# Graph attention on one core: the first head's bound columns computed on VectorE, its bound row laid across ahead of the last distance row

**Trace summary.** The page is one execution under the profiler, slowest core; times in us unless marked ns, Lnnn a source line. Parts: engine busy times, 40 slices in busy tenths (PEclk is TensorE's granted clock), DMA queues, the critical chain, the costliest instruction groups (busy, mean ns, idle before and its releaser), DMA issues.

```text
span 979.5 us, 18566 instructions
## 1 busy us (share of the span) xinstructions
PE 888.5 (91%) x5440; PEld 549.7 (56%) x5474; DVE 665.4 (68%) x1778; ACT 502.9 (51%) x1009; POOL 292.3 (30%) x424
## 2 busy tenths in 40 slices
PE   3999968999899989999999989889998998899898
PEld 1556736878787878787887855522233222322244
DVE  6399995676667666667666674676858776877561
ACT  6232103555555555565555563746755665566621
POOL 5030027444444545455444510021132210112000
PEclk9999987999999999999999999999999999999999
DMA  3020022111111111112111200000000000000120
GB/s 82 19 91 1 1 78 97 52 54 53 60 49 65 44 64 43 65 48 70 37 64 41 51 33 1 1 0 1 1 1 1 0 1 1 0 1 1 69 104 22
DMA packets 19145, 35.87 MB, mean 37 GB/s; under 512 B 5280, under 2 KB 11552, under 8 KB 18976
## 3 DMA queue, kind: packets, MB, share of 16 engines
q0 software_dynamic: 7104, 19.41, 6.7%
q1 hardware_dynamic: 12000, 15.95, 4.6%
HBM read 29.56 MB, written 5.79 MB: 36 GB/s over the span
## 4 chain that ended last, share of the span: by engine, by line
PE 76%; DVE 13%; ACT 5%; issue 3%; DMA 1%; POOL 1%; DVEq 0%; ACTq 0%; POOLq 0%
PE PS L1396 9%; PE PS L1258 7%; PE PS L1252 6%; PE PS L1381 5%; PE PS L1177 5%; PE PS L1178 5%; PE PS L1192 5%; PE PS L1127 5%; PE PS L1387 4%; PE PS L1249 3%; PE PS L1299 3%; DVE OHd L988 3%; PE PS L1170 3%; PE PS L1350 2%; PE PS L1183 2%
## 5 line engine op out<-in xcount | busy, mean ns | idle before, releaser
L399 POOL DMA_INDIRECT BT<-Qtab,gidx x148 | 150.4, 1016 | 96.3 <-DVE gidx L815 61.1
L546 ACT ACTIVATE OHe<-OHs,sew 128x128 bf16<-128x128 bf16 x408 | 126.6, 389 | 61.9 <-PE PS L1258 61.4
L413 POOL TENSOR_SCALAR KV<-BT,pid 128x256 bf16<-128x256 uint8 x74 | 69.9, 945 | 174.2 <-DVE MS L890 168.1
L988 DVE CUSTOM_DVE_ANT_0 OHd<-PS,n1T 128x1024 bf16<-128x1024 f32 x96 | 112.1, 1219 | 9.5 <-PE PS L1350 9.5
L557 ACT ACTIVATE m2s<-m2s 128x512 f32<-128x512 f32 x68 | 42.9, 630 | 107.9 <-DVE m2s L916 107.9
L930 DVE TENSOR_SCALAR OHd<-iotaN,dstf 128x1024 bf16<-128x1024 f16 x136 | 63.6, 507 | 37.0 <-PE PS L1258 37.0
L916 DVE TENSOR_TENSOR m2s<-PS,bm 128x512 f32<-128x512 f32 x68 | 46.9, 690 | 53.9 <-PE PS L1178 53.9
L1177 PE MATMUL PS<-Wm,m1T 128*128 128x256 f32 x276 | 83.2, 383 | 0.0
L1178 PE MATMUL PS<-Wm,m1T 128*128 128x256 f32 x276 | 82.6, 381 | 0.0
L1258 PE MATMUL PS<-OHs,m2s 128*128 128x128 f32 x544 | 79.5, 290 | 0.1
L452 POOL TENSOR_TENSOR zl<-AL,Sx 128x8 f32<-128x8 f32 x12 | 2.6, 216 | 257.0 <-DVE Sx L988 257.0
(11 more groups left out here) (350 smaller groups left out, 1723.9 us busy)
## 6 DMA issues: line engine op xcount, KB each, us to landing
BT<-Wtab SPq DMA_DIRECT2D x1, 4096.0 KB, 13.9
BT<-Qtab,gidx POOLq DMA_INDIRECT x148, 2.8
BT<-Stab SPq DMA_DIRECT2D x1, 2048.0 KB, 10.5
Wtab<-H SPq DMA_DIRECT2D x4, 512.0 KB, 2.9
Wtab<-cs SPq DMA_DIRECT2D x4, 512.0 KB, 3.0
Qtab<-BT SPq DMA_DIRECT2D x1, 1024.0 KB, 4.5
Wn<-in_L_gnn_Wn SPq DMA_DIRECT2D x1, 1024.0 KB, 5.4
x<-in_x SPq DMA_DIRECT2D x1, 512.0 KB, 4.1
```

What stands on the lines that cost most here:

```text
L399: g.indirect_dma_start(out=G[:, p % SLOTS, k, :], out_offset=None, in_=Qtab, in_offset=bass.IndirectOffsetOnAxis(ap=gidx[:, p, k:k + 1], a ...
L546: a.activation(OHe[:, k, j, :], OHs[:, k, :], ACT.Copy, scale=sew[:, j, bass.ds(2 * g + k, 1)])
L988: v.tensor_tensor_reduce(junk[n % 2], bank(4, 2), mask[:, i, :], 1.0, 2 * FAR, ALU.subtract, ALU.max, Sx[:, i, hd:hd + 1]).then_inc(S("gat ...
```

**Starting point.**

| what | value |
|---|---|
| time, median of 3 runs (lowest to highest) | 982.04 us (979.52 to 982.39) |
| time of the profiled execution, and its span | 979.52 us, 979.5 us |
| PE busy | 888.5 us, 91% of the span |
| DVE busy | 665.4 us, 68% |
| ACT busy | 502.9 us, 51% |
| POOL busy | 292.3 us, 30% |
| L988 masked maximum on DVE, 96 of them | mean 1219 ns |
| L999 tile begun on DVE | mean 1293 ns |
| L1387 bound added on PE, for each matmul | mean 382 ns |
| chain that ended last | PE 76%, DVE 13%, ACT 5%, POOL 1% |

**Computes.**

```python
h = (x @ W).reshape(n, H, C)
al_s = (h * a_s).sum(-1)
al_d = (h * a_d).sum(-1)
e = leaky_relu(al_s[src] + al_d[dst], 0.2)
m = segment_max(e, dst)                 # the bound under the exponential
ex = exp(e - m[dst])
alpha = ex / segment_sum(ex, dst)[dst]
out = segment_sum(h[src] * alpha[:, :, None], dst)
```

**Change tried.** The first head's bound column is computed by VectorE, behind its eighth maximum, where GpSimd did it before. The three scalings of the source columns stand ahead of that eighth maximum, where they stood behind it. TensorE writes the first bound row (bank 6) ahead of the last distance row, whose second half (bank 7) is now written first, and whose first half (bank 6) waits for the copy of the bound row. ScalarE begins the tile of block 1 ahead of the bound's copy.

```diff
# GpSimd
-                for hd in range(HEADS):
+                for hd in range(1, HEADS):
...
# ScalarE
-                for hd in range(1, HEADS):
+                for hd in range(1, HEADS - 1):
                     distance_out(hd)
...
                 eng.wait_ge(S("cols_ready"), l + 1)
                 eng.wait_ge(S("banks_clear"), l + 1)
+                ramp(0, 1)
                 for hd in range(HEADS):
...
                     a.activation(rowA[:, hd % 2, :], bank(6 + hd % 2), ACT.Copy).then_inc(S("rowA_out"), 1)
+                    if hd == 0:
+                        distance_out(HEADS - 1, (1, 0))
                     for j in range(NB):
                         n = HEADS * NB * l + NB * hd + j
-                        if j + 1 < NB:
+                        if j + 1 < NB and hd + j:
                             ramp(hd, j + 1)
...
# VectorE
-                for i in range(NB):
+                for i in range(NB - 1):
                     greatest(0, i)
                 eng.wait_ge(S("gat_ext"), 3 * l + 3)
                 link(v.tensor_scalar(s8[:], AL[:, :, 0:HEADS], 1.0 - SLOPE, None, ALU.mult))
                 v.tensor_scalar(n8[:], AL[:, :, 0:HEADS], SLOPE - 1.0, None, ALU.mult)
                 v.tensor_scalar(s2[:], AL[:, :, 0:HEADS], SLOPE, None, ALU.mult).then_inc(S("cols_ready"), 1)
                 eng.wait_ge(S("cols_ready"), l + 1)
+                greatest(0, NB - 1)
+                eng.wait_ge(S("gat_smax"), HEADS * NB * l + NB)
+                dcol = AL[:, :, HEADS]
+                link(v.tensor_tensor(zl[:, 0, :], dcol, Sx[:, :, 0], ALU.add))
+                link(v.scalar_tensor_tensor(lz[:, 0, :], zl[:, 0, :], SLOPE, zl[:, 0, :], ALU.mult, ALU.max))
+                link(v.tensor_tensor(Acol[:, 0, :], dcol, lz[:, 0, :], ALU.subtract))
...
+                for k in range(3):
+                    last = v.tensor_copy(Apart(k), halved(Acol[:, 0, :]))
+                    if k < 2:
+                        link(last)
+                        link(v.tensor_tensor(halved(Acol[:, 0, :]), halved(Acol[:, 0, :]), Apart(k), ALU.subtract))
+                last.then_inc(S("row_parts"), 1)
...
# TensorE
                     for half in range(2):
-                        if hd:
+                        if hd == HEADS - 1:
+                            half = 1 - half
+                            if half == 0:
+                                eng.wait_ge(S("rowA_out"), HEADS * l + 1)
+                        elif hd:
                             eng.wait_ge(S("drow_out"), 2 * (HEADS * l + hd) - 1 + half)
...
                 source_row(1)
-                distance_row(3)
-                eng.wait_ge(S("drow_out"), 2 * (HEADS * l + HEADS))
+                eng.wait_ge(S("drow_out"), 2 * (HEADS * l + HEADS - 1))
                 for hd in range(HEADS):
                     bound_row(hd)
+                    if hd == 0:
+                        distance_row(HEADS - 1)
+                    eng.wait_ge(S("rowA_out"), HEADS * l + hd + 1)
                     for j in range(NB):
                         bounded(hd, j)
+                        if hd == 0 and j == 1:
+                            eng.wait_ge(S("drow_out"), 2 * (HEADS * l + HEADS))
```

More of the change, by code:

```diff
@@ L433, in _ @@
             link = Chain(eng, S("pool_chain"))
-            link(g.memset(Apad[:], 0.0))
+            g.memset(Apad[:], 0.0).then_inc(S("pads_clear"), 1)
+            eng.wait_ge(S("pads_clear"), 1)
             for l in range(3):
@@ L444, in _ @@
                     g.sem_inc(S("lone_added"), 1)
-                for hd in range(HEADS):
+                for hd in range(1, HEADS):
                     n = HEADS * l + hd
                     i = n % 2
-                    if hd == 0:
+                    if hd == 1:
                         eng.wait_ge(S("gat_ext"), 3 * l + 3)
@@ L456, in _ @@
                     link(g.tensor_tensor(Acol[:, i, :], dcol, lz[:, i, :], ALU.subtract))
-                    if n:
-                        eng.wait_ge(S("rowT_done"), n)
+                    eng.wait_ge(S("rowT_done"), n)
                     for k in range(3):
@@ L604, in _, with distance_out @@
             for l in range(3):
-                def distance_out(hd):
-                    for half in range(2):
-                        eng.wait_ge(S("drow_done"), 2 * (HEADS * l + hd) + half + 1)
+                def distance_out(hd, halves=(0, 1)):
+                    for i, half in enumerate(halves):
+                        eng.wait_ge(S("drow_done"), 2 * (HEADS * l + hd) + i + 1)
                         a.activation(drow[hd][:, half * BANK:(half + 1) * BANK], bank(6 + half), ACT.Copy,
@@ L1018, in _ @@
                 eng.wait_ge(S("cols_ready"), l + 1)
+                greatest(0, NB - 1)
[4 more added lines that the diff above has]
+                link(v.tensor_tensor(Acol[:, 0, :], dcol, lz[:, 0, :], ALU.subtract))
+                if l == 0:
+                    eng.wait_ge(S("pads_clear"), 1)
+                else:
+                    eng.wait_ge(S("rowT_done"), HEADS * l)
+                for k in range(3):
[4 more added lines that the diff above has]
+                last.then_inc(S("row_parts"), 1)
                 between = {0: (0, 1), 1: (2, 3), 2: (4, 5), 3: (6,), 4: (7,)}
@@ L1372, in bound_row @@
                     last.then_inc(S("rowT_done"), 1)
-                    eng.wait_ge(S("rowA_out"), HEADS * l + hd + 1)
                 def bounded(hd, j):
```

**Estimate beforehand.** TensorE's waits at the start of the three attention layers were taken as the limit, then VectorE's queue ahead of block 2. 0.5 x 3 + 1.6 gave about 3 us, 1.5 without the clock: 979.4 us, range 977.2 to 981.8.

**Effect.** About level: a run takes 0.39% less time than it did.

The changed kernel took 977.86 us (median of 5 runs, 976.50 to 979.07), the kernel before 982.04 us: a ratio of 0.9961 with a 95% interval of 0.9947 to 0.9974, so 3.8 us less by the ratio (2.6 to 5.2); the two medians differ by 4.2. The forecast was 979.4 us in 977.2 to 981.8.

What follows compares the result with a forecast made beforehand.

Steps and rivals of the forecast that it cites:

- Block 1 begins at 5.3 us instead of 6.9: Start of each attention layer: TensorE reaches block 1's identity matmuls 5.3 us behind the last maximum's old end, before 6.9.
- Little of these 1.6 us lasts: Of block 1's earlier start, only 0.4 to 0.6 us in a layer remains at block 2, as VectorE's queue ends later.
- the size of that wait: TensorE, ready for block 2 at 8.6 us, waits 1.3 us for VectorE's tile, which ends at about 9.9.
- The eight small operations: The bound's chained operations on VectorE, about 0.25 us each, 2.0 us together, hidden behind the source row.
- the clock term: First layer's identity matmuls, 3.63 us instead of 1.98: another 1.6 us go if the clock stays up, somewhat likelier than not.
- The feared way to end slower: The new 1.3 us wait ahead of block 2 drops the clock in all three layers: about 984 us; slower had chance 0.08.

**Why the prediction held in its total, and where two of its terms were off.**

**The main cause.** The changed kernel took 3.8 us less (2.6 to 5.2), and 2.9 us of it are found at the starts of the three attention layers: from a layer's first maximum to the bound matmuls of block 2 it needed 18.5 us instead of 19.45, in each of the three layers, and the next head began 0.97 us earlier too, so nothing was given back. The cause is a shorter chain on TensorE and ScalarE: the bound row begins 1.9 us behind the last maximum (642.87 against 641.0 us) instead of 4.45 us behind it, after the distance row and its copy (642.56 against 638.11), the bound's own copy hides behind the distance row, and ScalarE's start of block 1's tile is out of the way. What ends the stretch now is VectorE, which begins block 2's tile 17.15 us behind the first maximum, as it did before. Before the change that tile was done 1.0 us ahead of TensorE's coming to it (18.44 against 19.47 us); now TensorE comes 0.86 us too early and waits.

**Which part does it.** ScalarE's early start of block 1's tile alone saved 0.59 us in a layer. VectorE's column alone, with the scalings moved, cost 0.51, since the three scalings now delay the last maximum and the column waits 2.8 us for its turn on TensorE. The new order together with the early start, but with the column left on GpSimd, saved 0.34, less than the early start alone. All together saved 0.97, 0.38 us on top of the early start: column and order gained only together. The column with the early start but in the old order was not run. This split rests on the stretches in the traces. Whole times do not show it: the kernel with the early start alone took 977.79 us, ratio 0.9968 (0.9958 to 0.9978), and the whole change 977.86 us, ratio 0.9961 (0.9947 to 0.9974). The prediction did not separate the parts, and gave the early start half a sentence.

**"Block 1 begins at 5.3 us instead of 6.9 behind the old end of the last maximum."** Right within 0.2 us: 645.56 us is 5.1 us behind it (the first maximum at 631.23 plus the 9.23 us that all eight took before). The early part of the chain was read correctly.

**"Little of these 1.6 us lasts, since VectorE has four maxima and block 2's tile to do first."** Right in mechanism, but more than half of them lasted: the trace shows TensorE waiting 0.86 us for that tile, where the prediction had 1.3. With one of the four maxima moved behind the tile the kernel took 975.0 us, ratio 0.9936 (0.9923 to 0.9949), and the stretch fell to 17.55 us.

**The step that failed first: the size of that wait.** The prediction had block 2 at 9.9 us behind the old end of the last maximum and 0.4 to 0.6 us saved in a layer; it came at 9.25, and 0.97 us were saved. The sum itself was off: block 0's tile begun at 0.5 + 2.0, its 1.29, four maxima of 1.15 and block 2's tile of 1.29 add up to 9.7, not 9.9. The eight small operations were priced at 0.25 us each, 2.0 us; they took 1.65, 0.21 from start to start, and block 0's tile began 1.6 us behind the maximum, as the last of them still ran. The first maximum behind that tile began 1.20 us after the tile did and not 1.29. The four maxima were priced rightly, at their distance of 1.14 to 1.15 us from start to start and not at their length of 1.22. Such a sum of many terms on one engine is better taken from start-to-start distances throughout.

**The step that failed second: the clock.** The prediction booked 1.6 us for the first layer, where the profile before had identity matmuls of 3.63 us instead of 1.98 at a mean granted clock of 0.71. A second profile of the unchanged kernel, with the same waits of 0.69, 0.77 and 0.40 us ahead of them, shows 1.98 us at full clock. This was one execution's fall and not a part of every execution; it was moreover the fastest of the first three (979.52 us), so the fall could not simply be taken off their median of 982.04. By the Trainium skill (TensorE: Matmul & The Clock Gate, "What's actually happening") the window that gates this clock runs freely and does not start with the kernel, so that the moment of a transition depends on where the work lands in it; the two profiles of one kernel agree with that.

**The total.** 0.5 us in three layers and 1.6 for the clock made 3.1, and the forecast of 979.4 us took 2.6 of them, as the clock term was held to be uncertain; 0.97 in three layers makes 2.9. One term too small and one that was not there cancelled each other: that 979.4 us came near 977.86 is in part luck. The feared way to end slower, a clock fall in the new wait ahead of block 2, did not happen in the profiled execution: the granted clock there is 1.00 in all three layers.

**What stays open.** The measured 3.8 us and the 2.9 us of the traces agree within the interval. With the early start alone they do not: 3.1 us measured (2.2 to 4.1), 1.4 in the trace from the first maximum to the end. In the profiles the first maximum begins anywhere from 626.95 to 631.73 us, although the work ahead of it does not differ but for how one wait on a cleared buffer is written, and between two profiles of the same kernel it moved by 0.35 and 0.55 us. The traces show two sources of this. One and the same ScalarE instruction at 175 us already begins between 1.7 us earlier and 0.8 us later than in the first profile of the kernel before. Behind that, each trace with a clock fall at 260 to 270 us lost 0.7 us there, and each with a fall at 510 to 530 us lost 1.2 to 1.4. What sets the start-up part, and whether the change shifts it, was not tried.

**What to carry to other kernels.**

A faster engine for a small step is worth nothing until the step's result is taken earlier, so look in the trace at who takes it, and when, before moving it. When the chain is shortened on one engine, write down the queue of the engine that feeds the next tile: here VectorE's four maxima took back half of the gain (block 1 began 1.8 us earlier, block 2 only 0.97), and moving one of them gave 0.95 us in each layer for an edit of two lines. A clock fall seen in one profile belongs in the range and not in the sum until a second profile of the same kernel shows it.

**What the runs showed of the hardware.**

A small GpSimd operation can take as long as the VectorE operation beside it. The timeline of the kernel before, second layer, the first head's column and then the second head's:

```profile
742.84 1.30 DVE L999 SCALAR_TENSOR_TENSOR PS<-msum,s,BT 128x1024 f32<-128x1024 f32 x1
...
743.10 1.14 POOL L454 TENSOR_SCALAR zl<-zl 128x8 f32<-128x8 f32 x1
...
758.10 0.24 POOL L454 TENSOR_SCALAR zl<-zl 128x8 f32<-128x8 f32 x1
...
759.92 1.29 DVE L999 SCALAR_TENSOR_TENSOR PS<-msum,s,BT 128x1024 f32<-128x1024 f32 x1 [2.42 <-ACT Wn L656]
...
760.11 1.17 POOL L460 CAST Apad<-Acol 128x8 bf16<-128x8 f32 x1
```

The same operation L454 on 128x8 elements took 0.24 us with no tile being begun, and 1.14 us while VectorE began one (it ended at 744.24, the tile at 744.14). L460, 0.22 us elsewhere, took 1.17 beside the next tile. In this trace GpSimd's operations of this size took over 1 us twelve times in the attention layers, and each time it ended within 0.15 us behind such a tile. So 0.9 of the 3.7 us of GpSimd's column was VectorE's own tile. The Trainium skill (SBUF — State Buffer, "SBUF: two separate sides") says that a VectorE operation with two SBUF inputs and a GpSimd operation that reads SBUF share one pair of ports, and that the second to start waits until the first is through; these rows agree with that. One row does not fit so plainly: the GpSimd operation in front (L453) began 0.02 us behind the tile, at 742.86, and took only 0.26 us.

The granted clock falls at similar times in different kernels: at 465 to 475 us in all eight profiles, at 720 to 730 us in all six of changed kernels and in neither of the kernel before, at 260 to 270 us in three. What a fall costs depends on where it lies: 1.6 us ahead of block 2 in the first profile of the kernel before, 1.2 to 1.4 at 510 to 530 us, 0.7 at 260 to 270 us. The fall at 720 to 730 us lies in the stage between two layers, where TensorE runs short matmuls with waits between them, and cost least: with it the whole first layer, start to start of the first maxima, took 101.64 us after the change, and 102.52 in the kernel before without it, a difference of 0.88 us where the second layer's is 0.97 (101.31 against 102.28). In the other changed kernels the first layer came out 0.2 to 0.4 us worse against the second in the same way.
